# Where the last attention slots stand inside the first expert blocks

**Profiler page.** How to read it: one execution, slowest core, us unless ns; L and a number is a source line. 1 busy time by engine, 2 the same in 40 slices (tenths; PEclk the granted TensorE clock), 3 DMA queues, 4 the chain that set the end, 5 groups by cost and what they waited for, 6 DMA issues and landing times. The chain is left out here.

```text
span 1314.3 us, 38151 instructions
## 1 busy us (share of the span) xinstructions
PE 1187.6 (90%) x12539; PEld 1053.3 (80%) x12540; DVE 989.4 (75%) x2950; ACT 808.5 (62%) x1642; POOL 588.6 (45%) x728
## 2 busy tenths in 40 slices
PE   5999999999999988689788999889999899898996
PEld 3677777777777765479788998888898899898896
DVE  5789999899989977768666766767667676776674
ACT  4677777767777645467455665655566556565652
POOL 5346766677667644436422222322233222322234
PEclk9999999999999988579899999999999999999998
DMA  5123333333333244357665665656656565566553
GB/s 171 36 88 96 101 113 106 106 101 102 110 111 100 69 154 144 100 179 188 165 176 143 167 166 145 155 148 159 167 145 160 146 175 147 153 167 159 150 147 39
DMA packets 106536, 175.93 MB, mean 134 GB/s; under 512 B 13040, under 2 KB 81840, under 8 KB 106288
## 3 DMA queue, kind: packets, MB, share of 16 engines
q1 hardware_dynamic: 72336, 130.44, 32.6%
q0 software_dynamic: 26592, 36.46, 13.6%
q10 hardware_dynamic: 7488, 7.47, 1.8%
HBM read 126.21 MB, written 47.60 MB: 132 GB/s over the span
## 5 line engine op out<-in xcount | busy, mean ns | idle before, releaser
L1467 POOL DMA_INDIRECT out_rows<-y_gated,block_tokens x142 | 222.3, 1565 | 485.0 <-DMA out_rows<-y_gated,block_tokens 404.0
L584 PE MATMUL bank<-block_T_hi,w_hi 128*128 128x256 f32 x1136 | 335.6, 295 | 65.6 <-DVE block_T_lo L1199 65.3
L586 PE MATMUL bank<-block_T_hi,w_lo 128*128 128x256 f32 x1136 | 323.7, 285 | 0.0
L585 PE MATMUL bank<-block_T_lo,w_hi 128*128 128x256 f32 x1136 | 323.5, 285 | 0.0
L584 PEld LDWEIGHTS bank<-block_T_hi,w_hi 128*128 128x128 f32 x1136 | 220.2, 194 | 77.7 <-issue 62.3
L820 ACT ACTIVATE act_hi<-act 128x512 fp32r<-128x512 f32 x142 | 89.6, 631 | 265.5 <-DVE act L1209 265.5
L585 PEld LDWEIGHTS bank<-block_T_lo,w_hi 128*128 128x128 f32 x1136 | 220.2, 194 | 0.0
L586 PEld LDWEIGHTS bank<-block_T_hi,w_lo 128*128 128x128 f32 x1136 | 219.8, 193 | 0.0
L702 ACT ACTIVATE probs_T<-bank 128x512 f32<-128x512 f32 x256 | 132.2, 602 | 77.4 <-PE bank L440 77.4
L1182 DVE TENSOR_TENSOR w_lo<-w_raw,w_hi 128x1024 fp32r<-128x1024 f32 x142 | 167.0, 1218 | 7.8 <-ACT w_hi L786 7.6
L903 DVE TENSOR_REDUCE row_max<-bank 128x4 f32<-128x512 f32 x256 | 157.9, 675 | 19.8 <-PE bank L421 19.8
(11 more groups left out here) (175 smaller groups left out, 2600.1 us busy)
## 6 DMA issues: line engine op xcount, KB each, us to landing
w_raw<-in_L_ffn_W SPq DMA_DIRECT2D x71, 1024.0 KB, 7.5
block_rows<-routed_rows SPq DMA_DIRECT2D x71, 272.0 KB, 3.1
x_in<-in_x SPq DMA_DIRECT2D x64, 128.0 KB, 2.4
ctx_T<-in_ctx SPq DMA_DIRECT2D x16, 512.0 KB, 3.9
x_res<-in_x SPq DMA_DIRECT2D x64, 128.0 KB, 2.7
out_rows<-x SPq DMA_DIRECT2D x64, 128.0 KB, 2.4
w_lo<-in_L_ffn_W ACTq DMA_DIRECT2D x8, 512.0 KB, 4.7
out_rows<-y_gated,block_tokens POOLq DMA_INDIRECT x142
```

The costliest lines, as they stand in the source:

```text
L584: mm(dst, w1h[k][:, c, at:at + P], xh[:, k, c, :], start=(c == 0), stop=False)
L585: mm(dst, w1h[k][:, c, at:at + P], xl[:, k, c, :], start=False, stop=False)
L586: last = mm(dst, w1l[k][:, c, at:at + P], xh[:, k, c, :], start=False, stop=(c == KC - 1))
L1467: nc.gpsimd.indirect_dma_start(out=out[:, :], out_offset=bass.IndirectOffsetOnAxis(ap=tk[:, u % U, t:t + 1], axis=0), in_=yg[:, u % 2, t, ...
```

**Starting point.**

- time, median of 3 runs: 1317.2 us (1307.9 to 1323.25)
- the profiled execution's own time: 1316.15 us
- its span: 1314.3 us
- TensorE (PE) busy: 1187.6 us, 90%
- VectorE (DVE) busy: 989.4 us, 75%
- ScalarE (ACT) busy: 808.5 us, 62%
- GpSimd (POOL) busy: 588.6 us, 45%
- TensorE busy, granted clock, 560 to 580 us: 14.41 of 20 us, 0.67
- the same, 580 to 600 us: 20.00 of 20 us, 0.94
- the same, 600 to 620 us: 19.43 of 20 us, 1.00
- the same, 620 to 640 us: 15.39 of 20 us, 0.83

**Computes.**

```python
x = x + xattn(layernorm(x), ctx_1024)      # q, k, v, softmax, W_out
def ffn(xf):                               # xf = layernorm(x), 8192 x 256
    logits = xf @ Wr + br
    topk_val, topk_idx = top_k(logits, 2)
    scores = softmax(topk_val)
    h = einsum('nd,edh->enh', xf, W1) + b1[:, None, :]
    a, g = split(h, 2, axis=-1)
    out_e = einsum('enh,ehd->end', silu(a) * g, W2) + b2[:, None, :]
    return sum over the two chosen experts of out_e * score
x = x + ffn(layernorm(x))
```

**Patch.** In the five drain slots three groups of instructions change places, on three engines. On TensorE the transposes of the normalised rows and the output product (squares_and_out) move from ahead of the expert block to between its two halves, and the ranks and logits from between the halves to behind the second. On ScalarE the slot's work moves from ahead of the block to behind the first silu. On VectorE last_sums moves from ahead of the block to where last_routing stood, and last_routing to behind the second act_lo. No instruction is added or taken away.

```diff
@@ TensorE, expert_slot
                 if between is not None:
+                    squares_and_out(between)
+                up_half(i, u, 1)
+                if between is not None:
                     ranks_and_logits(between)
-                up_half(i, u, 1)
@@ TensorE, the drain
             for k in range(GB + 1):
-                squares_and_out(NB + 1 + k)
                 expert_slot(k // U, k % U, NB + 1 + k)
@@ ScalarE, expert_slot
-            def expert_slot(i, u):
+            def expert_slot(i, u, between=None):
...
                 silu(i, u, 0)
+                if between is not None:
+                    slot(between)
                 act_hi(i, u, 0)
@@ ScalarE, the drain
             for k in range(GB + 1):
-                slot(NB + 1 + k)
-                expert_slot(k // U, k % U)
+                expert_slot(k // U, k % U, NB + 1 + k)
@@ VectorE, expert_slot
                 if between is not None:
-                    last_routing(between)
+                    last_sums(between)
                 act_lo(i, u, 0)
                 mult(i, u, 1)
...
                 if first:
                     w1_lo(i, u + 1)
+                if between is not None:
+                    last_routing(between)
                 if has(i, u - 1):
                     gate(i, u - 1)
@@ VectorE, the drain
             for k in range(GB + 1):
-                last_sums(NB + 1 + k)
                 expert_slot(k // U, k % U, NB + 1 + k)
```

**Outcome.** Slower: a run takes 0.68% more time than it did.

| | before | after |
|---|---|---|
| median (lowest to highest), 36 runs each | 1313.21 us (1306.82 to 1323.25) | 1322.61 us (1316.77 to 1329.53) |
| ratio to the kernel before, 95% interval | | 1.0068 (1.0053 to 1.0082) |
| span of the profiled execution | 1314.3 us | 1321.2 us |

The change makes the kernel slower by 0.68%; on 1313.21 us that is 8.9 us (7.0 to 10.8).

A forecast was written before the change was run, and what follows sets the result against it. The prediction took GpSimd's adds into out_rows to pace the kernel, so the end moves with block 3's add. The late routing, with block 0's 1.7 us in it, gave +2.8 us on a 1314 us span: 1320 us predicted, range 1311 to 1328.

The forecast's parts named there:

- the end moves with block 3's add: GpSimd's adds into out_rows set the pace behind the drain; from block 3's add at 629.41 us 67 blocks follow.
- at most 0.9 us of TensorE's wait of 4.02 us at slot 1: TensorE, slot 1: W1 split ended at 578.38, block 1's first half began at 579.25, so at most 0.9 us won.
- this split slips by 1.8 us and block 1 starts 0.9 us later: Slot 0: VectorE's transposes, product wait and residual sum come ahead of block 1's W1 split; it slips 1.8 us, block 1 0.9.
- block 0's add comes about 1.7 us later: Block 1's start 0.9 us later, with slot 1's product inside the block, puts block 0's add about 1.7 us later.
- the later routing delays the last eight scatters: Slot 4: VectorE's last routing goes behind the low part; GpSimd's last eight scatters and block 3's add come about 2.8 us later.
- the whole +2.8 us: The prediction's sum for the end of the kernel, equal to the delay of the last eight scatters and block 3's add.
- 621.3 and 618.63: Slot 4: routing's estimated end, 619.6, with the 1.7 us at 621.3; the first of the last eight scatters began at 618.63.

**Why the prediction had the direction and not the size.**

The main cause of the 0.68% is a store that waits in SyncE's queue ahead of loads. The change moves the residual sum x2 into the first expert blocks, so it comes later; SyncE's queue has the store of x2 ahead of the loads of the next blocks' rows and W1, and the load of block 3's W1 was issued at 588.43 us instead of 582.29. ScalarE waited 4.63 us for it, TensorE 2.92 us for the rows that ScalarE makes behind it, and block 3's add into out_rows came 9.6 us later, counted from the last attention product. With nothing but the loads put ahead of the store, that add was only 3.6 us late and the ratio to the kernel before fell from 1.0068 to 1.0043. With the routing (ranks, logits and last_routing) put back to its old place, the ratio was 1.0069 with the loads late and 1.0027 with the loads ahead of the store. The same edit of SyncE in the kernel before changed nothing that could be measured (1.0015, interval 0.999 to 1.004).

How much of the loss it is, is known roughly. At block 3's add the two pairs differ by 6.0 and 5.3 us, but 1.5 us of the first and 0.2 of the second are there already at block 0's add, and the 1.5 us come from TensorE's granted clock, which rose earlier in that execution, and not from the loads. By the measured times they differ by 3.3 and 5.5 us. So about 5 us of 9.6 are the late loads. With the loads on time block 3's add is still 3.4 to 3.6 us late, and that is left to the order inside the block itself.

Point by point:

- That the end moves with block 3's add: right. Over the seven altered kernels that add moved by -0.7 to +9.6 us, and the measured time with it, each shift within or at the edge of the interval of its time. From block 3's add to the last it was 678.9 us before and 677.4 after (673.5 to 687.0 over all eight kernels, one execution each).
- That at most 0.9 us of TensorE's wait of 4.02 us at slot 1 can be won, because the W1 split of block 1 ended at 578.38, and that this split slips by 1.8 us and block 1 starts 0.9 us later: right, with sizes a little off. Counted from the last attention product the split ended 1.5 us later, TensorE waited 5.56 us until it was done, and block 1's first product stood 20.4 us behind the last attention product against 19.7 before, 0.7 us later.
- That block 0's add comes about 1.7 us later: 2.3 us, near enough for one execution. In the execution with the loads ahead of the store it was 0.8 us, since TensorE's clock rose earlier there.
- That the later routing delays the last eight scatters, and block 3's add with them, which makes up the whole +2.8 us: this step failed. The scatters waited 0.42 us for the routing, where 0.30 us is the usual gap, since block 2's adds and the two earlier scatters were later still, and with the routing alone put back the kernel took 1.0069 of the time before, no less than with the whole change. (The two times it was worked out from, 621.3 and 618.63, are 2.7 us apart.) The delay of block 0's add was real and points the same way, but that the sum had the right sign and a time inside the range owes more to luck than to this term.
- The step that was left out: the sum followed the moved instructions on TensorE, ScalarE, VectorE and GpSimd, and not the queue of SyncE, whose code the diff does not touch. The row that would have shown it was at hand in the trace of before: the store at 579.94 us, right behind x2 at 579.49, then the loads at 581.09 and 582.29. The forecast of +2.8 us was a third of the 8.9 measured.
- What makes a late W1 dear seems to be the new order. In the kernel before, with the loads made late by a wait (W1 issued at 587.09 us), the ratio was 1.0004 (0.9984 to 1.0023) and block 3's add 3.0 us late; in the changed kernel the late loads were worth about 5 us. With ScalarE's row normalisation alone put ahead of the W1 split, TensorE's wait of 2.92 us vanished, block 3's add came 2.5 us earlier and the ratio was 1.0046. (In the trial in the kernel before ScalarE waited 1.9 us less for W1, so the two aren't an exact pair.)

What stays open: which instruction costs the 3.5 us that remain. With the routing behind the second half they show as 13.3 to 13.8 us between the adds of blocks 1 and 2, against 10.2 to 10.6 in the kernels with the routing ahead of it; with the routing ahead they show at block 0's add, 3.1 us late. A part may be TensorE's clock: from 580 to 600 us it was granted 0.94 in the kernel before, 0.95 with the loads ahead of the store, where block 0's add was 0.8 us late, and 0.84 with the change and with both the loads and the routing altered, where it was 2.3 and 3.1 us late. No run took these apart.

**What to carry to other kernels.**

When an instruction moves later on one engine, look for who waits for its result on the engines that the diff does not touch, and for what stands behind that waiter in its queue: a store that waits for a late value holds up the loads behind it (here the two stores waited 21.5 us in place of 13.9, and a W1 load was issued 6.1 us later). In such a queue put the loads for the blocks ahead of the store before the producer is moved; the store on another queue should do the same, which no run tried. And an operand of the next product (here the normalised rows) should not stand behind work that itself waits for a transfer.

**What was not expected of the hardware.**

An indirect add into out_rows was issued in 1.54 us in the long stretch, as the median of all 142 is in the kernel before, but block 1's first add took 3.30 us in all three kernels that have the routing behind the second half and 1.60 to 2.48 us in the five that do not. In those three the first add of block 2 then waited for the transfer to land: in the kernel with the loads first, the second add of block 1 began at 605.08 us, a W1 load was issued at 605.75, and the next add came at 615.05, freed by the landing:

```profile
601.47 3.30 POOL L1470 DMA_INDIRECT out_rows<-y_gated,block_tokens  x1 [3.73 <-DVE y_gated L1227]
605.08 1.84 POOL L1470 DMA_INDIRECT out_rows<-y_gated,block_tokens  x1 [0.30 <-issue]
...
615.05 1.60 POOL L1470 DMA_INDIRECT out_rows<-y_gated,block_tokens  x1 [5.55 <-DMA out_rows<-y_gated,block_tokens]
```

In the kernel before, the second add was issued by 605.23 us, ahead of the W1 load at 607.20, and had landed by 611.44. That the 1 MB load ahead of the add's packets makes it late fits these rows, and those of the other kernels: in the three a W1 load was issued before the second add's issue ended, in the five 0.9 us or more behind it. It was not tried by itself. As to the long issue: in the kernels before and after, the three issues of over 2 us (2.44, 2.16 and 3.30) all began while VectorE was making the low part of a W1; three others that began so took 1.56, 1.57 and 1.75 us, so the overlap alone does not account for it.
